# A graph network on one core: wider blocks of sums, counting on VectorE, batched waits, and ScalarE taking both halves of the transforms

## The chip, the core and the metric

One core of a Trainium2 chip runs the whole program in one launch. The metric is device microseconds of one execution. The kernel before takes 2224.28 us in the median of 3 runs (2221.99 to 2227.12).

TensorE multiplies matrices into PSUM, which has eight banks of 2 KB per partition, so 512 float32 columns each. VectorE and ScalarE work on SBUF and PSUM. GpSimd here does little but issue indirect DMAs, which gather rows of a table in HBM by a list of indices. SyncE (SP) issues the other DMAs. The engines run their own instruction streams and meet at semaphores.

## What is computed

3125 nodes with 128 features, 53125 edges sorted by destination (17 per node on average, a loop on each node included), 8 kinds of edge. Three layers of a relational graph convolution with a mean per kind and destination, and then one GIN layer:

```python
def rgcn_conv(x, edge_index, edge_type, W, root, bias):
    out = x @ root + bias
    for r in range(8):
        mask = edge_type == r
        msg = where(mask[:, None], (x @ W[r])[src], 0)
        agg = segment_sum(msg, dst); cnt = segment_sum(mask, dst)
        out = out + agg / maximum(cnt, 1.0)[:, None]
    return out

h = maximum(layernorm(x), 0)
for l in 1..3: h = relu(rgcn_conv(h, edges, type, W[l], root[l], b[l]))
x = x + h
h0 = maximum(layernorm(x), 0)
h = h0 + segment_sum(h0[src], dst)
h = relu(h @ gin_W1 + gin_b1) @ gin_W2 + gin_b2
out = x + batchnorm(h) * gamma + beta + h0
```

## The kernel before

**Tables and gathers.** Nodes come in 25 blocks of 128 (the last holds 53). For each relational layer (L = 0, 1, 2) the features of a block, kept with features on the partitions in `xT`, are multiplied by the 8 relation matrices (`transform`, L263): two halves of four relations, each a matmul of 512 columns into a PSUM bank of its own (`ps_h`, four banks, so two blocks in flight). A float32 matmul shows as two passes in the trace. ScalarE copies half 0 and VectorE half 1 into one of three slots of `stage` (`evacuate`, L353), and SyncE stores the slot's halves into the table `h_table` in HBM (`store_rows`, L466). When a whole table is stored, GpSimd begins the layer: 416 tiles of 128 edges, and for each tile one indirect DMA that gathers the 128 rows by `idx` into one of 24 slots of `rows` (L581). Every eighth gather waits until the slots' former sums are done. Layer 3 (GIN) gathers rows of `xr_table`.

**Sums.** As edges are sorted, a tile's destinations lie in a window of 64 nodes, which starts at `start_of[t]`. VectorE builds a selection matrix per tile (`select`, L420: `iota == dst`, times `norm`, the reciprocal of the count), eight tiles deep, each waiting for the tile eight earlier. TensorE multiplies the gathered rows by it and adds into the block's sums in PSUM (`sum_tile`, L291: one matmul, two where the window crosses a block border). A block's sums are opened by the root term (`open_block`, L278) in one of two banks `ps_agg`. In layer 2 the operands are the other way round, so that sums come out with nodes on the partitions, and the selection is one or two blocks wide.

**Counts.** In layer 0 VectorE compares each tile's keys (destination and kind) with the keys of the tile and of 64 neighbours on each side (`match_tile`, L405, 256 columns), the neighbours' keys coming in `chunks` of 16 tiles by DMA. TensorE sums the matches over partitions (`count_tile`, L308, three or four small matmuls into `ps_cnt`), and VectorE takes reciprocals per eight tiles.

**Closing a block.** In layers 0 and 1 ScalarE applies bias and ReLU (`close_rel`, L361) into `xT`, then copies half 0 of the block's next transform; its transforms come 3 and 5 tiles behind its last sum, VectorE's copy 10, the store 16. In layer 2 VectorE adds the sums to `x_rows` (`close_residual`), takes mean and variance, ScalarE and VectorE normalise (`close_ln`, `close_rstd`, `close_keep`), and SyncE stores `xr_rows`. In layer 3 ScalarE and TensorE run the two GIN matmuls per block (`close_gin`, `gin_first`, `gin_second`). All engines take their work in the order written in their stream; a block whose lags reach past tile 415 is finished behind the loop over tiles.

**Start.** SyncE loads, VectorE takes the statistics of x, TensorE turns blocks by fours, and layer 0's table is made in groups of four blocks (`table0`). Behind the third group (`BRANCH`) all engines read a flag: where the edges' order breaks the windows (`LOW`, `HIGH`), a slow general path is taken instead (`Else`). ScalarE's `table0` asks for the statistics of the group three ahead before its copies; VectorE takes them behind its copies of the group before. The tail normalises over nodes, turns blocks back on TensorE and stores the output.

## Time and profile before

| | kernel before |
|---|---|
| median of 3 runs, us | 2224.28 (2221.99 to 2227.12) |
| profiled execution, us | 2224.65 |
| its span, first to last instruction, us | 2222.6 |
| TensorE matmul busy, us | 1722.7 (78%) |
| VectorE busy, us | 734.1 (33%) |
| ScalarE busy, us | 121.6 (5%) |
| GpSimd busy, us | 1580.0 (71%) |
| TensorE's mean granted clock, of 2.4 GHz | 0.556 |

The profile is one execution. Times are microseconds from the start of its span. PE is TensorE, DVE VectorE, ACT ScalarE, POOL GpSimd, SPq the queue in which SyncE issues DMAs; L581 is line 581. The granted clock is a share of 2.4 GHz, so 0.50 is 1.2 GHz. The chain of waits follows the work that ended last backwards, at each step to what released it; "issue" is time in which the engine waited for nothing that the profile shows. The timeline lists instructions in order of time, equal ones merged with their number, and in brackets the idle time ahead of them and what ended it.

### The profile page before, as it was taken

The page shows a single profiled execution, that of the slowest core. Times are in us where ns is not written, and L with a number is a line of the kernel's source. Part 1 is how long each engine was busy: PE and PEld are TensorE (multiplying, and loading weights), DVE is VectorE, ACT ScalarE, POOL GpSimd, SP SyncE. Part 2 cuts the span into 40 slices and gives each one's busy share as a digit, 9 for nine tenths or more (in the row PEclk, how much of TensorE's full clock was granted, in tenths as well). Part 3 has the DMA queues.
Part 4 walks back from the last instruction along what each step waited for, and adds up shares of the span by engine and source line. Part 5 has one row for each costly group of instructions (what it writes and reads, how often), then busy time and mean ns, then how long its engine had stood idle before and what let it go on. Part 6 is the DMA issues. An engine that isn't in the chain of part 4 may idle for free.

```text
span 2222.6 us, 21659 instructions
## 1 busy us (share of the span) xinstructions
PE 1722.7 (78%) x6818; PEld 1344.4 (60%) x6818; DVE 734.1 (33%) x2494; ACT 121.6 (5%) x276; POOL 1580.0 (71%) x1671
## 2 busy tenths in 40 slices
PE   4799999899968787777767777677776777777776
PEld 2477777777746666656645555555554665666654
DVE  5544454444422222222223333333332222222222
ACT  2100000000000000000000000000000000000001
POOL 0377777777767777777757777777776777777774
PEclk9755555555555555555556565565565555555555
DMA  6544443444222222222322222222221222222222
GB/s 220 204 122 131 137 138 116 137 142 136 77 73 81 73 81 74 80 82 71 82 70 56 56 55 57 56 55 56 56 56 49 53 53 52 54 53 53 53 53 62
DMA packets 94625, 186.94 MB, mean 84 GB/s; under 512 B 31138, under 2 KB 45358, under 8 KB 91182
## 3 DMA queue, kind: packets, MB, share of 16 engines
q0 software_dynamic: 53248, 109.16, 19.6%
q1 hardware_dynamic: 41262, 76.33, 9.9%
q8 instruction: 62, 1.02, 0.2%
q14 instruction: 53, 0.43, 0.1%
HBM read 142.59 MB, written 42.77 MB: 83 GB/s over the span
## 4 chain that ended last, share of the span: by engine, by line
POOL 46%; issue 16%; DMA 6%; PE 5%; DVE 0%; ACT 0%; DVEq 0%; POOLq 0%
POOL rows L581 46%; DMA rows<-h_table,idx 4%; PE ps_agg L303 3%; DMA rows<-xr_table,src_i 2%; PE ps_h L274 1%; PE ps_agg L300 1%; DMA h_table<-stage 0%; PE ps_h L930 0%; PE ps_agg L286 0%; ACT sel L662 0%; PE ps_agg L285 0%; PE ps_agg L283 0%; PE ps_agg L289 0%; DMA xr_table<-xr_rows 0%; DVE stage L358 0%
## 5 line engine op out<-in xcount | busy, mean ns | idle before, releaser
L581 POOL DMA_INDIRECT rows<-h_table,idx x1248 | 1183.3, 948 | 483.7 <-issue 376.9
L303 PE MATMUL ps_agg<-sel,rows 128*128 128x64 f32 (+16 forms) x3648 | 1031.3, 408 | 284.2 <-DMA rows<-h_table,idx 136.6
L303 PEld LDWEIGHTS ps_agg<-sel,rows 128*128 128x128 f32 x3648 | 876.7, 317 | 502.8 <-DMA rows<-h_table,idx 229.7
L581 POOL DMA_INDIRECT rows<-xr_table,src_i x416 | 393.0, 945 | 133.7 <-issue 120.7
L300 PE MATMUL ps_agg<-rows,sel 128*128 128x128 f32 x1216 | 349.3, 431 | 147.1 <-DMA rows<-h_table,idx 125.3
L300 PEld LDWEIGHTS ps_agg<-rows,sel 128*128 128x128 f32 x1216 | 258.7, 291 | 236.0 <-DMA rows<-h_table,idx 229.1
L435 DVE TENSOR_SCALAR sel<-iota,dst_f,norm 128x64 f32<-128x64 f32 x832 | 264.8, 331 | 305.7 <-PE ps_agg L303 304.7
L430 DVE TENSOR_SCALAR sel<-iota,dst_f,norm 128x128 f32<-128x128 f32 (+1 forms) x416 | 159.0, 385 | 333.8 <-PE ps_agg L300 333.0
L274 PE MATMUL ps_h<-w_all,xT 128*128 128x512 f32 x300 | 244.5, 936 | 8.8 <-ACT stage L358 5.6
L438 DVE TENSOR_SCALAR sel<-iota,dst_f 128x64 f32<-128x64 f32 x416 | 109.5, 265 | 399.9 <-PE ps_agg L303 399.8
L412 DVE TENSOR_SCALAR match<-chunks,key_f 128x256 bf16<-128x256 f32 x416 | 150.4, 363 | 0.0
L358 DVE COPY stage<-ps_h 128x512 f32<-128x512 f32 x75 | 51.7, 690 | 291.5 <-PE ps_h L274 288.2
L317 PEld LDWEIGHTS ps_cnt<-ones_b,match 128*128 128x128 bf16 x414 | 109.7, 265 | 0.2
L274 PEld LDWEIGHTS ps_h<-w_all,xT 128*128 128x128 f32 x300 | 72.0, 281 | 37.1 <-issue 27.2
L324 PE MATMUL ps_cnt<-ones_b,match 128*64 128x1 bf16 x415 | 88.3, 213 | 0.0
L322 PE MATMUL ps_cnt<-ones_b,match 128*64 128x1 bf16 x415 | 87.4, 211 | 0.0
L317 PE MATMUL ps_cnt<-ones_b,match 128*128 128x1 bf16 x414 | 83.0, 200 | 0.0
L322 PEld LDWEIGHTS ps_cnt<-ones_b,match 128*64 128x64 bf16 x415 | 52.1, 126 | 28.5
L363 ACT ACTIVATE xT<-ps_agg,vecs 128x128 f32<-128x128 f32 x50 | 18.4, 368 | 782.8 <-PE ps_agg L303 782.8
L358 ACT COPY stage<-ps_h 128x512 f32<-128x512 f32 x75 | 43.6, 586 | 253.4 <-PE ps_h L274 250.6
L324 PEld LDWEIGHTS ps_cnt<-ones_b,match 128*64 128x64 bf16 x415 | 53.1, 128 | 0.0
L283 PE MATMUL ps_agg<-xT,w_all 128*128 128x128 f32 x100 | 37.6, 480 | 10.9 <-DMA rows<-h_table,idx 10.9
(79 smaller groups left out, 354.6 us busy)
## 6 DMA issues: line engine op xcount, KB each, us to landing
h_table<-stage SPq DMA_DIRECT2D x150, 256.0 KB
chunks<-key_rows SPq DMA_DIRECT2D x26, 1088.0 KB, 6.0
rows<-h_table,idx POOLq DMA_INDIRECT x1248, 2.5
rows<-xr_table,src_i POOLq DMA_INDIRECT x416, 2.5
xr_table<-xr_rows SPq DMA_DIRECT2D x25, 64.0 KB, 1.9
x_rows<-in_x SPq DMA_DIRECT2D x6, 256.0 KB, 5.3
w_all<-in_W SPq DMA_DIRECT2D x3, 512.0 KB, 8.4
out<-xr_rows SPq DMA_DIRECT2D x6, 256.0 KB
```

The costliest lines, as they stand in the source:

```text
L274: nc.tensor.matmul(ps_h[2 * (H % 2) + half][:], xT[:, block_of(b)], w_all[:, L, 4 * half:4 * half + 4, :].rearrange("p r o -> p (r o)"), s ...
L300: mm = nc.tensor.matmul(psum[:, 0:P], sel[:, G % SELS, P * n:P * n + P], rows[:, G % SLOTS, :], start=False, stop=(t == last[b]))
L303: mm = nc.tensor.matmul(psum[:, in_block:in_block + width], rows[:, G % SLOTS, :], sel[:, G % SELS, in_window:in_window + width], start=Fa ...
L317: nc.tensor.matmul(psum[:, c:c + 1], mine[:, HALO:HALO + P], ones_b[:], start=True, stop=False)
L322: mm = nc.tensor.matmul(high, match[:, (t + 1) % MATCHES, 0:HALO], ones_b[:], start=False, stop=True)
L324: mm = nc.tensor.matmul(low, match[:, (t - 1) % MATCHES, HALO + P:2 * P], ones_b[:], start=False, stop=True)
L358: copy(stage[:, H % STAGES, 512 * half:512 * half + 512], ps_h[2 * (H % 2) + half][:]).then_inc((s_evA, s_evD)[half], 1)
L412: nc.vector.tensor_scalar(match[:, t % MATCHES, :], chunks[:, c % 2, at:at + 2 * P], key_f[:, t:t + 1], None, ALU.is_equal).then_inc(s_mat ...
L430: nc.vector.tensor_scalar(sel[:, G % SELS, 0:width], iota[:, P * b:P * b + width], dst, norm[:, t:t + 1], ALU.is_equal, ALU.mult).then_inc ...
L435: nc.vector.tensor_scalar(sel[:, G % SELS, 0:SPAN], here, dst, norm[:, t:t + 1], ALU.is_equal, ALU.mult).then_inc(s_sel, 1)
L438: nc.vector.tensor_scalar(sel[:, G % SELS, 0:SPAN], here, dst, None, ALU.is_equal).then_inc(s_sel, 1)
L581: pool.indirect_dma_start(rows[:, slot, :], None, table, bass.IndirectOffsetOnAxis(ap=column, axis=0)).then_inc(landed, 16)
```

## The change

- Sums stand four blocks to a bank (`SUM_BLOCKS`: 4, 4, 4, 4, 4, 3, 1, 1), in three banks; a window crosses a border only between such spans. Closing, normalising and the GIN matmuls go by spans. Layer 2 sums like the others; ScalarE closes the span (`close_hid`) and TensorE turns it back (`turn_back`) before VectorE's residual.
- The windows of a batch of eight tiles start at fixed steps of 7 nodes, so the gate's upper limit falls from 596 to 528.
- Counts: VectorE reduces the eight match matrices of a batch over their columns (`count_batch`); TensorE counts nothing.
- 32 slots of rows and 32 selections of 64 columns. VectorE selects eight tiles behind one wait; TensorE waits for selections and signals sums once per eight tiles.
- `ps_h` has three banks, through which the halves rotate. Layer 0's halves are copied as before; in later layers ScalarE copies both. The halves of a span's blocks follow each other by three tiles.
- The third bias is loaded as a column. SyncE orders chunk loads and stores of layer 1's table by hand.

```diff
-SLOTS = 24
+SLOTS = 32
 BATCH = 8
-SELS = 8
...
+SELS = 32
...
+SUM_BLOCKS = (4, 4, 4, 4, 4, 3, 1, 1)
+BANKS = 3
+H_BANKS = 3
...
+    start_of = [P * (t - t % BATCH) // DEG - LEAD + STEP * (t % BATCH) for t in range(TILES)]
...
+    def turn_of(b, half):
+
+        k = sums_with[b]
+        return last[k] + 3 + 3 * (2 * (b - span_of[k][0]) + half)
...
+        def half_bank(L, b, half):
+            return ps_h[(2 * table_of(L, b) + half) % H_BANKS]
...
-            if H >= 2:
-                pe.wait_ge((s_evA, s_evD)[half], H - 1)
-            nc.tensor.matmul(ps_h[2 * (H % 2) + half][:], xT[:, block_of(b)],
+            earlier = 2 * table_of(L, b) + half - H_BANKS
+            if earlier >= 0:
+                pe.wait_ge((s_evA, s_evD)[earlier % 2], earlier // 2 + 1)
+            nc.tensor.matmul(half_bank(L, b, half)[:], xT[:, block_of(b)],
...
         def sum_tile(pe, L, t):
             G = TILES * L + t
+            if G % BATCH == 0:
+                pe.wait_ge(s_sel, G // BATCH + 1)
             pe.wait_ge(s_row[G % SLOTS], 16 * (G // SLOTS + 1))
...
+            for k, at, in_window, width in pieces(t):
+                if t == first[k]:
+                    open_sums(pe, L, k)
+                mm = nc.tensor.matmul(sums_of(L, k)[:, at:at + width], rows[:, G % SLOTS, :],
+                                      sel[:, G % SELS, in_window:in_window + width], start=False, stop=(t == last[k]))
+                if t == last[k] and k < SUMS - 1:
+                    mm.then_inc(s_sums, 1)
+            if t % BATCH == BATCH - 1:
+                mm.then_inc(s_mm, 1)
+
+        def turn_back(pe, k):
+
+            pe.wait_ge(s_close, SUMS * LAST_REL + k + 1)
...
+            for n in range(SUM_BLOCKS[k]):
+                mm = nc.tensor.transpose(ps_h[k % H_BANKS][:, P * n:P * n + P], hid[:, k % 2, P * n:P * n + P], ident[:])
+            mm.then_inc(s_hturn, 1)
...
+        def scalar_layer(act, L, fast):
+            for k in range(SUMS):
+                if L < LAST_REL:
+                    close_rel(act, L, k, fast)
+                    for b in range(*span_of[k]):
+                        evacuate(act, nc.scalar.copy, L + 1, b, 0)
+                        evacuate(act, nc.scalar.copy, L + 1, b, 1)
+                elif L == LAST_REL:
+                    close_hid(act, k, fast)
+                    close_ln(act, k)
+                else:
+                    close_agg(act, k, fast)
+                    close_gin(act, k)
...
+        def count_batch(dve, g):
...
+            for n in range(BATCH):
+                at = P * (BATCH * g % CHUNK + n)
+                done = nc.vector.tensor_scalar(match[:, n, :], chunks[:, c % 2, at:at + 2 * P],
+                                               key_f[:, BATCH * g + n:BATCH * g + n + 1], None, ALU.is_equal)
+            done.then_inc(s_match, 1)
+            dve.wait_ge(s_match, g + 1)
+            nc.vector.reduce_sum(count[:, g % 2, :], match[:], AXIS_X).then_inc(s_count, 1)
+            dve.wait_ge(s_count, g + 1)
+            nc.vector.reciprocal(norm[:, BATCH * g:BATCH * g + BATCH], count[:, g % 2, :]).then_inc(s_norm, 1)
+
+        def select(dve, L, g):
+
+            B = TILES // BATCH * L + g
+            if B >= SELS // BATCH:
+                dve.wait_ge(s_mm, B - SELS // BATCH + 1)
+            if L == 0:
+                dve.wait_ge(s_norm, g + 1)
+            for t in range(BATCH * g, BATCH * g + BATCH):
...
+        def close_residual(dve, k):
+            b0, b1 = span_of[k]
+            dve.wait_ge(s_hturn, k + 1)
...
+                for c in range(2, CHUNKS):
+                    sp.wait_ge(s_match, CHUNK // BATCH * (c - 1))
+                    load_chunk(sp, c)
+                    for b in range(BLOCKS):
+                        if CHUNK * (c - 3) <= turn_of(b, 1) < CHUNK * (c - 2):
+                            store_rows(sp, 1, b)
...
                         if G % BATCH == 0 and G >= SLOTS:
-                            pool.wait_ge(s_mm, G + BATCH - SLOTS)
+                            pool.wait_ge(s_mm, (G + BATCH - SLOTS) // BATCH)
...
+                    for g in range(TILES // BATCH):
+                        if L == 0 and g == 0:
+                            count_batch(dve, 0)
+                        select(dve, L, g)
+                        if L == 0 and g + 1 < TILES // BATCH:
+                            count_batch(dve, g + 1)
...
                 for L in range(LAYERS):
                     for t in range(TILES):
                         sum_tile(pe, L, t)
-                        if L == 0 and t + AHEAD - CNT_LAG < TILES:
-                            count_tile(pe, t + AHEAD - CNT_LAG)
```

## Rows read from the trace of the kernel before

**Rows 1.** The page's chain that ended last, shares of the span by engine.
```profile
POOL 46%; issue 16%; DMA 6%; PE 5%; DVE 0%; ACT 0%; DVEq 0%; POOLq 0%
```
**Rows 2.** GpSimd's timeline (start, us, engine, line): each layer's first and last gather.
```profile
87.39 1.18 POOL L581 DMA_INDIRECT rows<-h_table,idx  x1 [82.53 <-DMA h_table<-stage]
...
608.47 0.94 POOL L581 DMA_INDIRECT rows<-h_table,idx  x1 [0.30 <-issue]
619.45 0.94 POOL L581 DMA_INDIRECT rows<-h_table,idx  x1 [10.04 <-issue]
...
1137.76 0.94 POOL L581 DMA_INDIRECT rows<-h_table,idx  x1 [0.30 <-issue]
1149.04 0.94 POOL L581 DMA_INDIRECT rows<-h_table,idx  x1 [10.34 <-DMA h_table<-stage]
1151.69 0.94 POOL L581 DMA_INDIRECT rows<-h_table,idx  x1 [1.72 <-issue]
...
1671.01 0.94 POOL L581 DMA_INDIRECT rows<-h_table,idx  x1 [0.30 <-issue]
1679.23 0.94 POOL L581 DMA_INDIRECT rows<-xr_table,src_i  x1 [7.28 <-DMA xr_table<-xr_rows]
...
2197.75 0.94 POOL L581 DMA_INDIRECT rows<-xr_table,src_i  x1 [0.30 <-issue]
```
**Rows 3.** Timeline of all engines in the start, transforms and copies.
```profile
39.34 0.59 ACT L358 COPY stage<-ps_h 128x512 f32<-128x512 f32 x1 [2.80 <-DMA h_table<-stage]
...
47.85 3.60 PE L274 MATMUL ps_h<-w_all,xT 128*128 128x512 f32 x8
...
52.18 3.67 PE L274 MATMUL ps_h<-w_all,xT 128*128 128x512 f32 x8 [0.72 <-ACT stage L358]
```
**Rows 4.** Timeline from layer 0 to layer 1.
```profile
610.19 2.02 PE L274 MATMUL ps_h<-w_all,xT 128*128 128x512 f32 x2
...
612.47 3.52 PE L274 MATMUL ps_h<-w_all,xT 128*128 128x512 f32 x6
612.73 0.37 ACT L363 ACTIVATE xT<-ps_agg,vecs 128x128 f32<-128x128 f32 x1
...
614.30 0.69 DVE L358 COPY stage<-ps_h 128x512 f32<-128x512 f32 x1 [11.82 <-PE ps_h L274]
...
616.74 0.32 SPq L473 DMA_DIRECT2D h_table<-stage  x1
```
**Rows 5.** Table by stretch: PE, PEld, DVE, ACT, POOL busy (instructions), PEclk, DMA, GB/s.
```profile
612.00:617.00 5.00, 3.98 (x9) 1.82 (x8) 1.67 (x4) 1.44 (x3) 0.00 (x0) 0.81 0.36 134
```
**Rows 6.** Timeline from layer 2 to layer 3.
```profile
1674.51 0.80 PE L300 MATMUL ps_agg<-rows,sel 128*128 128x128 f32 x2 [1.09 <-DMA rows<-h_table,idx]
1675.34 0.29 DVE L443 SCALAR_TENSOR_TENSOR x_rows<-ps_agg,x_rows 128x128 f32<-128x128 f32 x1 [3.13 <-PE ps_agg L300]
```
**Rows 7.** Groups by line and shape: busy us, mean ns of one, idle before.
```profile
L435 DVE TENSOR_SCALAR sel<-iota,dst_f,norm 128x64 f32<-128x64 f32 x832 | 264.8, 331 | 305.7 <-PE ps_agg L303 304.7 <-DVE norm L417 0.2
L412 DVE TENSOR_SCALAR match<-chunks,key_f 128x256 bf16<-128x256 f32 x416 | 150.4, 363 | 0.0
L358 ACT COPY stage<-ps_h 128x512 f32<-128x512 f32 x75 | 43.6, 586 | 253.4 <-PE ps_h L274 250.6 <-DMA h_table<-stage 2.8
L930 PE MATMUL ps_h<-ident,sel 128*128 128x128 f32 x25 | 5.1, 357 | 7.2 <-ACT sel L662 7.1
L702 DVE TENSOR_REDUCE small<-rows 128x1 f32<-128x1664 f32 x1 | 1.9, 1879 | 0.0
L818 DVE BATCH_NORM_AGGREGATE small<-bn 128x2 f32<-128x150 f32 x1 | 0.8, 831 | 3.1 <-issue 3.1
```
**Rows 8.** Timeline in layer 2: a gather beside a VectorE add.
```profile
1610.75 0.94 POOL L581 DMA_INDIRECT rows<-h_table,idx  x1 [0.30 <-issue]
...
1611.97 0.28 DVE L459 TENSOR_TENSOR x_rows<-x_rows,xr_rows 128x128 f32<-128x128 f32 x1
1612.00 1.08 POOL L581 DMA_INDIRECT rows<-h_table,idx  x1 [0.30 <-issue]
```

More of the change, by code:

```diff
@@ L48, in plan @@
     assert (blocks - 1) * per_block < tiles <= blocks * per_block
-    assert tiles % CHUNK == 0 and edges == per_block * nodes
+    assert tiles % CHUNK == 0 and edges == per_block * nodes and sum(SUM_BLOCKS) == blocks
     return tiles, blocks, per_block
@@ L178, in gnn_kernel @@
         s_match = sem("s_match")
[L179 removed]
+        s_count = sem("s_count")
         s_norm = sem("s_norm")
@@ new lines, in close_ln @@
+        def close_ln(act, k):
+            b0, b1 = span_of[k]
+            act.wait_ge(s_mv, GROUPS + k + 1)
+            nc.scalar.activation(ln_sd[:, b0:b1], ln_mv[:, b0:b1, 1], ACT.Sqrt, bias=vecs[:, 7:8]).then_inc(s_sd, 1)
+            act.wait_ge(s_nm, k + 1)
+            for b in range(b0, b1):
+                done = nc.scalar.activation(xr_rows[:, b, :], x_rows[:, b, :], ACT.Relu, bias=ln_nm[:, b:b + 1],
+                                            scale=ln_rs[:, b:b + 1])
+            done.then_inc(s_xr, 1)
@@ new lines, in _ @@
+                    for g in range(TILES // BATCH):
[4 more added lines that the diff above has]
+                            count_batch(dve, g + 1)
+                        for k in range(SUMS):
+                            if L == LAST_REL:
+                                if behind(last[k] + 4, g):
+                                    close_residual(dve, k)
+                                if behind(last[k] + 8, g):
+                                    close_rstd(dve, k)
+                                if behind(last[k] + 16, g):
+                                    close_keep(dve, k)
+                            elif L == GIN and behind(last[k] + 24, g):
+                                close_stats(dve, k)
@@ new lines, in _ @@
+                    for k in range(SUMS):
+                        if L == LAST_REL:
+                            if late(last[k] + 4):
+                                close_residual(dve, k)
+                            if late(last[k] + 8):
+                                close_rstd(dve, k)
+                            if late(last[k] + 16):
+                                close_keep(dve, k)
+                        elif L == GIN and late(last[k] + 24):
+                            close_stats(dve, k)
@@ L866, in _ @@
                     table0(g)
-                for t in range(AHEAD - CNT_LAG):
-                    count_tile(pe, t)
                 for L in range(LAYERS):
@@ new lines, in _ @@
+                        for k in range(SUMS):
+                            if L == LAST_REL and last[k] + 3 == t:
+                                turn_back(pe, k)
+                            if L == GIN and last[k] + 3 == t:
+                                gin_first(pe, k)
+                            if L == GIN and last[k] + 7 == t:
+                                gin_second(pe, k)
+                    if L < LAST_REL:
+                        for b in range(BLOCKS):
+                            for half in range(2):
+                                if turn_of(b, half) >= TILES:
+                                    transform(pe, L + 1, b, half)
@@ L895, in _ @@
+                    for k in range(SUMS):
+                        if L == LAST_REL and last[k] + 3 >= TILES:
+                            turn_back(pe, k)
+                        if L == GIN and last[k] + 3 >= TILES:
+                            gin_first(pe, k)
+                        if L == GIN and last[k] + 7 >= TILES:
+                            gin_second(pe, k)
             with pe.Else():
```

495 lines of the change are left out of this document (197 added, 298 removed).

## The prediction

> **What bounds the kernel now.** I read the page's chain of waits first: GpSimd's gathers (L581) and the "issue" gaps between them make 62% of it, TensorE 5%, VectorE 0% [rows 1]. So the busy shares of TensorE and VectorE decide nothing by themselves. The second view is GpSimd's timeline, where I looked for two things: how even the gathers of a layer are, and how long GpSimd stands between two layers. Layer 0 runs from its first gather at 87.39 us to its last at 608.47, so 521.08 us; layer 1 518.31; layer 2 521.97, of which one step of 2.65 us behind its first gather; layer 3 518.52 [rows 2]. With 415 steps the best layer gives 518.31 / 415 = 1.249 us per gather. The four layers make 2079.9 us. The rest of the span of 2222.6 us is 87.4 before the first gather, gaps of 11.0, 11.3 and 8.2 us between the layers, and 24.9 behind the last gather [rows 2].
>
> The change leaves all 1664 gathers as they are. It can act on three things only: what a layer has over the best one (2.8 + 3.7 + 0.2 = 6.6 us), the time to the first gather, and the hand-overs and the tail. I take them in turn, against the profiled execution's 2224.65 us (2.05 us lie outside its span). That run is 0.37 us above the median of 2224.28, and I take this off at the end.
>
> **Waits once per eight tiles.** GpSimd's wait every eight gathers is now on a batch 24 tiles back, 24 x 1.249 = 30 us. A row lands and is summed within some 4 us (layer 2's last gather starts at 1671.01, its sum ends at 1675.31 [rows 2, 6]), so nothing is gained or lost. VectorE's eight selects wait together and TensorE waits for eight at once, but VectorE is 24 to 32 tiles ahead: nothing.
>
> **Keys counted on VectorE.** TensorE loses three count matmuls per tile, which lay beside the gathers: no gain. VectorE gets one reduction of 2048 elements per eight tiles. The one reduction in the trace took 1879 ns for 1664 elements [rows 7], so 2.31 us. With eight matches at 363 ns, eight selects at 331 ns [rows 7] and some 0.2 us for the reciprocal, eight tiles cost 2.90 + 2.31 + 0.2 + 2.65 = 8.06 us, against 8 x 1.249 = 9.99 us of gathers. The cover is 1.9 us per eight tiles; each us beyond it would cost 52 us. Layer 0's first sum waits for the first batch, 8 us behind VectorE's last copy, while gathers fill 32 slots (40 us): nothing. On SyncE's queue the stores of layer 1's table now stand behind chunk loads that wait for counts. The first of them (block 0, due at tile 77) stands behind the count of tile 95, done 12 x 8.06 = 97 us after VectorE starts; tile 77 is there 78 x 1.249 = 97 us after the first gather. Level, and the next user of that staging slot comes 15 tiles later: nothing.
>
> **Collisions of gathers with VectorE.** A gather that opens just after a VectorE add of two SBUF operands began took 1.08 us where others of its stretch take 0.94 [rows 8]. That is what makes the excess of the layers. In layer 0 the 416 matches and 416 selects (289 us of VectorE by [rows 7]) go with 2.8 us, so 0.0097 us per us. These stay. In layers 1 and 3 the selects hardly collide now, since each follows TensorE tile by tile. In runs of eight they lie across about two gathers; at layer 0's rate, 416 x 331 ns = 138 us of selects cost 1.3 us per layer, so I add 1.3 to each. In layer 2 wide selects become narrow and 25 adds become 8 longer ones: I take -0.5. Sum +2.1. The bounds are wide: -6.6 if every excess goes, and +44 if two gathers per run lose the 0.14 us of [rows 8] in three layers (3 x 52 x 2 x 0.14). I stay by layer 0, the row with as dense a VectorE.
>
> **The start.** Half-table transforms now rotate through three PSUM banks, not four. At 47.85 us TensorE issues eight passes (four halves) in 3.60 us, fills the four banks, and stands until ScalarE's first copy frees one at 52.18 [rows 3]; by the code ScalarE itself waits there for VectorE's statistics, which follow VectorE's last copy of the group. With three banks the fourth half, not the fifth, starts at 52.18, so the group ends one half later, 3.67 / 4 = 0.92 us, and the next group's statistics move with it. This pattern stands three times before the branch. In the first, ScalarE waited 2.80 us for a store [rows 3], which hides 0.3 us. So 3 x 0.92 - 0.3 = +2.4. Behind the branch TensorE is the bound and the copies are prompt: nothing more, and the matches taken out of that stretch are worth nothing. Bounds: 0 (the stores set the pace) and 6 (all three halves at the low clock, 2.02 us [rows 4]).
>
> **The two hand-overs with a table.** Before, ScalarE copies first halves and VectorE second ones, and ScalarE closes the last block at 612.73, between its copies, so TensorE runs three halves in one train from 612.47 to 615.99 [rows 4]. Now ScalarE's queue is: copy of block 23's second half, close of block 24, then its two copies. The copy can start where VectorE's did, 614.30, and takes 0.59 [rows 4, 7]; the close takes 0.37 [rows 4], so 615.3; a half of 0.9, its copy beside the second half, and the last copy 0.59, which gives 617.8 with the waits between. The last store was issued at 616.74 [rows 4]: +1.1 each, +2.2 for two. TensorE was granted 0.81 of its full clock in this stretch [rows 5]. If it is at 1.2 GHz for the whole train, each of the two halves costs 2.02, not 0.9, and block 22's second half, which now falls at tile 412, adds 2.0: 1.1 + 2.2 + 2.0 = 5.3 each. If the denser train lifts the clock to 2.4 GHz earlier, it costs nothing. I take 1.1.
>
> **Layer 2 to 3.** Before, VectorE reads the last sums at 1675.34, at once behind TensorE's last pass [rows 6]. Now ScalarE closes them (0.37), TensorE turns them (0.36 [rows 7]), then VectorE goes on: +0.85 with the waits. ScalarE has to finish block 23's normalisation first, which now starts later by the same close and turn: some +0.6. Together +1.4, bounds 0.5 and 3.
>
> **The tail.** The last aggregate reads 48 elements, not 150; it took 0.83 us [rows 7]: -0.5, bounds -0.8 and 0. Three banks for the output are enough, as VectorE keeps pace there.
>
> **Sum.** 2.1 + 2.4 + 2.2 + 1.4 - 0.5 = +7.6 us: 2224.65 + 7.6 - 0.37 = 2231.9 us, 0.34% slower. The case's own bounds run from about 2226 to 2246.
>
> **Rivals.** (A) Not slower: the collisions go. A run of selects starts on TensorE's last tile of a batch, at a fixed phase to the gathers. If that phase lets the gathers open ahead of an operation, the excess of 6.6 goes instead of growing by 2.1: 2231.9 - 8.7 = 2223.2, no change; if the start is hidden by its stores too, 2220.8. For it: layer 3's 416 selects cost at most 0.2 us over layer 1 [rows 2]. Against it: layer 0 keeps a dense VectorE without a fixed phase. It decides where fewer than some 50 of the 1664 gathers lose 0.14 us (7 us).
>
> (B) The runs hold gathers each time: 44 - 2.1 more, 2274. For it: [rows 8]. Against it: in layer 0 matches and selects fill over half the time and yet cost 2.8 us. The Trainium skill (SBUF — State Buffer, "Who interferes with whom") says that VectorE in a two-port mode, or GpSimd, whichever issues first, holds the shared ports for its whole instruction and the other fully blocks. Taken at its word for every run, that speaks against this change and is this rival; layer 0's 2.8 us are far less than its 289 us of such operations would allow.
>
> (C) VectorE becomes layer 0's bound, or its reduction holds gathers: at twice the row's price a batch takes 10.4 us, 0.4 x 52 = 19 us more, 2251; if each reduction held a gather for 1.7 us, 88 us more, 2320. Only one reduction is in the trace, ahead of all gathers, so neither is excluded.
>
> That the fast branch is not taken would cost milliseconds; the gate is narrower now (deviations up to 528 instead of 596), but the inputs reach 244, so it has no chance.
>
> **How the numbers follow.** Forecast 0.66, A 0.22, B 0.08, C 0.04. The range takes in A's and the forecast's bounds and the cheaper part of B and C: 2221 to 2252. Some 0.2% (4.4 us) is about what a measurement of this kernel can tell from no change, so slower begins at 2228.7. Of the forecast 0.53 lies above it and 0.13 below; A gives 0.14 no change and 0.08 faster; B and C are slower. Faster 0.08, same 0.27, slower 0.65.
>
> **What would show it.** First gather near 89.8 us; layer lengths near 521.1, 519.6, 521.5 and 519.8; gaps of 12.1, 12.4 and 9.6; a tail of 24.4. A first gather at 87.4 refutes the start; a layer over 525 us shows B or C, and then the length of single gathers against the 0.94 of [rows 8] tells whether they were held or waited for sums. I am wrong if the layers' excess moves by more than the start and the hand-overs together, 6 us.

## The result and the profile after

The changed kernel takes 2317.64 us (median of 8 runs, 2311.37 to 2321.84), the kernel before beside it 2224.97: a ratio of 1.0416, 95% interval 1.0401 to 1.0431. It is slower, as forecast, but by 93 us and not by 7.6, far above the range. The profiled execution has a span of 2310.8 us. GpSimd's timeline of the kernel after, each layer's first and last gather, answers to [rows 2]:

```profile
91.14 1.10 POOL L628 DMA_INDIRECT rows<-h_table,idx  x1 [85.54 <-DMA h_table<-stage]
...
690.18 0.94 POOL L628 DMA_INDIRECT rows<-h_table,idx  x1 [0.30 <-issue]
704.54 0.94 POOL L628 DMA_INDIRECT rows<-h_table,idx  x1 [13.42 <-DMA h_table<-stage]
...
1222.85 0.94 POOL L628 DMA_INDIRECT rows<-h_table,idx  x1 [0.30 <-issue]
1237.79 0.94 POOL L628 DMA_INDIRECT rows<-h_table,idx  x1 [14.00 <-DMA h_table<-stage]
...
1758.45 0.94 POOL L628 DMA_INDIRECT rows<-h_table,idx  x1 [0.30 <-issue]
1767.51 0.99 POOL L628 DMA_INDIRECT rows<-xr_table,src_i  x1 [8.12 <-DMA xr_table<-xr_rows]
...
2286.10 0.94 POOL L628 DMA_INDIRECT rows<-xr_table,src_i  x1 [0.30 <-issue]
```

| stretch, us | before | forecast | after | moved |
|---|---|---|---|---|
| to the first gather | 87.39 | 89.8 | 91.14 | +3.75 |
| layer 0 | 521.08 | 521.1 | 599.04 | +77.96 |
| gap 0 to 1 | 10.98 | 12.1 | 14.36 | +3.38 |
| layer 1 | 518.31 | 519.6 | 518.31 | 0.00 |
| gap 1 to 2 | 11.28 | 12.4 | 14.94 | +3.66 |
| layer 2 | 521.97 | 521.5 | 520.66 | -1.31 |
| gap 2 to 3 | 8.22 | 9.6 | 9.06 | +0.84 |
| layer 3 | 518.52 | 519.8 | 518.59 | +0.07 |
| tail | 24.85 | 24.4 | 24.70 | -0.15 |

The moves add up to 88.2, the difference of the two spans (2310.8 - 2222.6). Layer 0 has 88% of it. What its gathers do stands in the groups of GpSimd's instructions in layer 0 (count, busy us, mean ns of one, idle before), the kernel before first and then the kernel after:

```profile
L581 POOL DMA_INDIRECT rows<-h_table,idx x416 | 395.5, 951 | 209.0 <-issue 122.8 <-DMA h_table<-stage 82.5 <-PE ps_agg L303 3.7
L628 POOL DMA_INDIRECT rows<-h_table,idx x416 | 473.5, 1138 | 212.0 <-issue 126.5 <-DMA h_table<-stage 85.5
```

187 ns more for each of 416 gathers are 78 us: the whole loss of the layer lies inside gathers, not in waits between them. The timelines of GpSimd and VectorE in one order of time, kernel after (start, us; x8 is a run of eight), show which; so do the like fences of the experiments below:

```profile
106.78 1.89 DVE L469 TENSOR_SCALAR sel<-iota,dst_f,norm 128x64 f32<-128x64 f32 x8
107.10 0.95 POOL L628 DMA_INDIRECT rows<-h_table,idx  x1 [0.30 <-issue]
108.35 2.53 POOL L628 DMA_INDIRECT rows<-h_table,idx  x1 [0.30 <-issue]
108.59 2.18 DVE L450 TENSOR_SCALAR match<-chunks,key_f 128x256 bf16<-128x256 f32 x8
110.80 2.29 DVE L454 TENSOR_REDUCE count<-match 128x8 f32<-128x2048 bf16 x1
111.19 0.94 POOL L628 DMA_INDIRECT rows<-h_table,idx  x1 [0.31 <-issue]
112.44 0.94 POOL L628 DMA_INDIRECT rows<-h_table,idx  x1 [0.30 <-issue]
```

Gathers inside the eight selects and inside the reduction keep their 0.94 us. The one at 108.35 meets the eight matches, takes 2.53 us and ends at 110.88, just behind the run's end at 110.77. In this trace 51 runs of matches lie within layer 0's gathers, and 47 of them hold one gather each, until 0.1 or 0.8 us behind the run's end. Beyond the usual 0.944 us the 47 take 80.6 us, so 1.7 us per held gather. Which gather is held goes by where it falls: all 47 began between 0.62 us ahead of the run's first match and 0.44 us behind it, and the 18 gathers that met a run but began outside that stretch took at most 0.95 us. VectorE itself is no bound here: selects, matches, reduction and reciprocal take 6.6 us of the 9.99 us that eight gathers need.

### The profile page after: what moved, and what is told of

Its sections match the earlier page's. It is cut to its first block, busy times and chain, and to the rows that moved or that the text cites. A ratio compares the mean times of both kernels' runs of the same rounds, so it can differ in the third digit from the quotient of the medians.

```text
span 2310.8 us, 13665 instructions
## 1 busy us (share of the span) xinstructions
PE 1423.0 (62%) x4287; PEld 1026.7 (44%) x4287; DVE 679.5 (29%) x2410; ACT 128.1 (6%) x232; POOL 1658.5 (72%) x1671
## 4 chain that ended last, share of the span: by engine, by line
POOL 70%; issue 22%; PE 4%; DMA 1%; DVE 1%; ACT 1%; SPq 0%; POOLq 0%; DVEq 0%; ACTq 0%
POOL rows L628 70%; PE ps_h L294 3%; PE ps_agg L320 1%; DMA rows<-h_table,idx 0%; DMA x_rows<-in_x 0%; DMA h_table<-stage 0%; DVE xr_rows L439 0%; DVE ln_stat L426 0%; PE ps_agg L957 0%; SPq L552 0%; DMA rows<-xr_table,src_i 0%; ACT stage L368 0%; DVE stage L368 0%; ACT sel L698 0%; DVE ln_mv L430 0%
## 5 line engine op out<-in xcount | busy, mean ns | idle before, releaser
L320 PE MATMUL ps_agg<-sel,rows 128*128 128x64 f32 (+15 forms) x3776 | 1136.4, 425 | 813.3 <-DMA rows<-h_table,idx 616.1
L628 POOL DMA_INDIRECT rows<-h_table,idx x1248 | 1261.4, 1011 | 492.3 <-issue 379.4
L320 PEld LDWEIGHTS ps_agg<-sel,rows 128*128 128x128 f32 x3776 | 924.5, 316 | 1165.6 <-DMA rows<-h_table,idx 732.5
L469 DVE TENSOR_SCALAR sel<-iota,dst_f,norm 128x64 f32<-128x64 f32 x1248 | 297.1, 335 | 1059.8 <-PE ps_agg L320 1059.4
L471 DVE TENSOR_SCALAR sel<-iota,dst_f 128x64 f32<-128x64 f32 x416 | 75.1, 278 | 407.0 <-PE ps_agg L320 407.0
L454 DVE TENSOR_REDUCE count<-match 128x8 f32<-128x2048 bf16 x52 | 118.9, 2286 | 1.8
L450 DVE TENSOR_SCALAR match<-chunks,key_f 128x256 bf16<-128x256 f32 x416 | 114.4, 347 | 0.0
L368 ACT COPY stage<-ps_h 128x512 f32<-128x512 f32 x125 | 72.8, 585 | 376.3 <-PE ps_h L294 369.5
L303 PE MATMUL ps_agg<-xT,w_all 128*128 128x512 f32 (+2 forms) x48 | 39.8, 933 | 19.5 <-issue 12.1
L368 DVE COPY stage<-ps_h 128x512 f32<-128x512 f32 x25 | 17.2, 688 | 31.7 <-PE ps_h L294 31.7
```

Source lines behind the costliest of these rows:

```text
L303: nc.tensor.matmul(psum, w_all[:, L, REL, :], xT[:, nodes_in(k)], start=True, stop=False)
L320: mm = nc.tensor.matmul(sums_of(L, k)[:, at:at + width], rows[:, G % SLOTS, :], sel[:, G % SELS, in_window:in_window + width], start=False ...
L368: copy(stage[:, H % STAGES, 512 * half:512 * half + 512], half_bank(L, b, half)[:]).then_inc((s_evA, s_evD)[half], 1)
L450: done = nc.vector.tensor_scalar(match[:, n, :], chunks[:, c % 2, at:at + 2 * P], key_f[:, BATCH * g + n:BATCH * g + n + 1], None, ALU.is_ ...
L454: nc.vector.reduce_sum(count[:, g % 2, :], match[:], AXIS_X).then_inc(s_count, 1)
L469: done = nc.vector.tensor_scalar(mine, here, dst, norm[:, t:t + 1], ALU.is_equal, ALU.mult)
```

## The experiments

Theory M: an unbroken run of matches holds the gather that it meets until the run ends. Rival R: the reduction, or VectorE's load, holds gathers or sums (the prediction's case C). The measured values of all runs stand in one table; "layer 0" is first to last gather in the one profiled execution of each, the time is a median, and the ratio is to the kernel before beside the same runs.

| run | layer 0, us | time, us | ratio (95%) |
|---|---|---|---|
| e1_alternate | 518.95 | 2235.34 | 1.0058 (1.0041 to 1.0074) |
| e2_two_sums | 608.41 | 2322.27 | 1.0446 (1.0425 to 1.0467) |
| e3_odd | 592.13 | 2304.59, one run | none |
| e5_before_runs | 519.33 | 2223.81 | 1.0002 (0.9992 to 1.0012) |
| e6_updates | 601.50 | 2315.30 | 1.0407 (1.0366 to 1.0447) |
| e7_waits | 599.50 | 2317.32 | 1.0416 (1.0383 to 1.0448) |
| e8_halves | 519.32 | 2235.71 | 1.0052 (1.0032 to 1.0072) |
| e9_before_bare | 520.16 | 2224.45 | 0.9994 (0.9983 to 1.0006) |
| e10_places | 588.84 | 2311.43 | 1.0386 (1.0309 to 1.0463) |
| e11_drain | 519.55 | 2237.46 | 1.0046 (1.0023 to 1.0068) |
| e12_before_sums | 520.49 | 2223.65 | 0.9987 (0.9976 to 0.9999) |
| e13_fours | 556.91 | 2274.73 | 1.0221 (1.0192 to 1.0251) |
| e14_before_behind | 596.85 | 2301.52 | 1.0350 (1.0331 to 1.0369) |
| e15_banks | 519.04 | 2231.72 | 1.0037 (1.0023 to 1.0050) |
| e16_vector | 519.14 | 2230.95 | 1.0029 (1.0018 to 1.0040) |
| e17_all | 519.12 | 2223.78 | 0.9997 (0.9988 to 1.0007) |

### First: the run or the reduction

e1, the matches between the selects:

```diff
             for t in range(BATCH * g, BATCH * g + BATCH):
...
+                if L == 0 and g + 1 < TILES // BATCH:
+                    match_one(dve, g + 1, t - BATCH * g)
...
-                            count_batch(dve, g + 1)
+                            sum_matches(dve, g + 1)
```

> The changed kernel with layer 0's matches of the next eight tiles set one by one between the selects of this eight (select, match, select, match), the same instructions in another order; the reduction and the reciprocal stay. Theory M (an unbroken run of eight 256-column matches holds the gather it meets until the run ends, 52 times about 1.5 us): layer 0 goes from 599 back to 521 to 524 us, the median to about 2241 us. Rival R (the reduction, or VectorE's load in layer 0, holds gathers or sums): layer 0 stays at 595 to 602 us, the median at 2312 to 2322.

Layer 0 came to 518.95 us, below that of the kernel before: the order of the same instructions is worth 80 us.

e2, a second reduction:

```diff
+            nc.vector.reduce_sum(spare[:], match[:], AXIS_X)
             nc.vector.reduce_sum(count[:, g % 2, :], match[:], AXIS_X).then_inc(s_count, 1)
```

> The changed kernel with layer 0's reduction of the matches made twice for each eight tiles, the first time into a spare tile. Some 2.3 us more of VectorE per eight tiles, 8.9 in all against 9.99 of gathers. Theory M (the run of matches holds the gathers, the reduction none): layer 0 stays at 595 to 605 us, the time within 6 us of 2317.6. Rival R (the reduction holds a gather for 1.5 us or so): layer 0 near 675 us, the time near 2395.

Layer 0 grew by 9.4 us, a little more than M allowed (3.4 above its bound), and not by the 76 of R. The reduction does not hold gathers: the 104 that lie inside reductions here took 0.945 us on average. The 9.4 us are held gathers again, 50 in place of 47 (89.9 us in place of 80.6). That number runs from 41 to 50 in the profiles that keep the order (e2, e3, e6, e7, e10), and the times of the kernel after alone lie 10 us apart, so the second reduction is not shown to cost anything.

e3, an odd number of columns:

```diff
-                done = nc.vector.tensor_scalar(match[:, n, :], chunks[:, c % 2, at:at + 2 * P],
+                done = nc.vector.tensor_scalar(match[:, n, 0:2 * P - 1], chunks[:, c % 2, at:at + 2 * P - 1],
```

> The changed kernel with matches and reduction over 255 of the 256 columns, the order kept; the last column of the window is left out, which changes no count where a tile's keys do not reach it. An odd number of columns is meant to take the matches out of VectorE's faster mode, which their duration would show (272 ns spacing in the run of the changed kernel). Theory M, if the mode is what holds a gather: layer 0 at 521 to 530 us, time near 2242. If their duration does not change, or if any long run of matches holds a gather in whatever mode: layer 0 at 595 to 625. Rival R (reduction): 595 to 602.

The mean of one match was 348 ns against 347, so nothing shows that the edit changed how the matches run, and layer 0 stayed long (592.13, with 43 gathers held). Whether a mode of VectorE matters stays open; it wasn't tried in another way.

e5, the runs put into the kernel before:

```diff
-                        if L == 0 and t + AHEAD < TILES:
-                            match_tile(dve, t + AHEAD)
+                        if L == 0 and t % NORM == 0 and t + AHEAD < TILES:
+                            for n in range(NORM):
+                                match_tile(dve, t + AHEAD + n)
```

> The kernel before with its 400 later matches issued in runs of eight, every eighth tile (34 buffers for matches in place of 18); counts stay on TensorE, there is no reduction in the loop. Theory M (the unbroken run of matches holds a gather): layer 0 from 521 to about 595 us, the median near 2300. Rival R (reduction, or VectorE's load): layer 0 stays at 521 to 524, the median at 2225 to 2228.

No change at all. So a run of matches by itself does not hold a gather, and theory M as it stood falls, though e1 shows that the run is needed. Something else of the change is needed with it.

### Second: bare operations, and their width

e6 and e7, an increment on each match, or a wait ahead of each that is met already:

```diff
+                if n < BATCH - 1:
+                    done.then_inc(s_one, 1)
```

```diff
+                dve.wait_ge(s_idx, 1)
                 done = nc.vector.tensor_scalar(match[:, n, :], chunks[:, c % 2, at:at + 2 * P],
```

> The changed kernel, its order kept; each of the eight matches now increments a semaphore of its own, which nobody waits for. In the kernel before with runs of eight (e5) every match had such an increment and a wait, and its layer 0 took 519.3 us. Theory U (a run holds a gather only where its operations stand bare, with neither increment nor wait between them): layer 0 from 599 to 519 to 523 us, the time to about 2237 us. Rival W (the increment plays no part; e5 differs by its waits, or by selects that wait for TensorE): layer 0 stays near 599, the time near 2318.

> The changed kernel, its order kept; each of the eight matches now waits on a semaphore whose value was reached long before, without an increment. If a wait opens the run as theory U has it: layer 0 at 519 to 523 us, the time near 2237. If only the increment opens it, or neither does: layer 0 near 599, the time near 2318.

Neither did anything (601.50 and 599.50). e9, the kernel before with the runs bare:

```diff
+        def match_run(dve, t):
...
+            for n in range(NORM):
...
+            done.then_inc(s_match, NORM)
```

> The kernel before with its 400 later matches in runs of eight as in e5, but bare: one wait ahead of the run and one increment of eight behind it. Theory U: layer 0 from 519 us to 570 to 600 us (50 runs, 1.0 to 1.6 us each), the time to 2273 to 2303. Rival W (what the change adds beside the run, its reduction or its waits once per eight tiles, is needed): layer 0 at 519 to 524, the time near 2225.

520.16: theory U falls on both sides. The timeline of e9 shows how a run that does not hold looks:

```profile
305.21 0.27 DVE L447 TENSOR_SCALAR sel<-iota,dst_f,norm 128x64 f32<-128x64 f32 x1
305.40 2.61 DVE L423 TENSOR_SCALAR match<-chunks,key_f 128x256 bf16<-128x256 f32 x8
305.71 0.94 POOL L593 DMA_INDIRECT rows<-h_table,idx  x1 [0.30 <-issue]
306.96 0.94 POOL L593 DMA_INDIRECT rows<-h_table,idx  x1 [0.30 <-issue]
```

Here two gathers keep their 0.94 us and VectorE's run is 2.61 us long, not 2.18: VectorE pays 0.43 us itself. Single matches of this run, from the same timeline, show where:

```profile
305.95 0.34 DVE L423 TENSOR_SCALAR match<-chunks,key_f 128x256 bf16<-128x256 f32 x1
...
306.22 0.55 DVE L423 TENSOR_SCALAR match<-chunks,key_f 128x256 bf16<-128x256 f32 x1
...
307.47 0.55 DVE L423 TENSOR_SCALAR match<-chunks,key_f 128x256 bf16<-128x256 f32 x1
```

Two matches take 0.55 us in place of 0.34, and each of them ends 0.12 us behind a gather. In the kernel after the run keeps its 2.18 us and the gather pays.

e8, each match as two of 128 columns:

```diff
-                done = nc.vector.tensor_scalar(match[:, n, :], chunks[:, c % 2, at:at + 2 * P],
+                for h in range(2):
+                    done = nc.vector.tensor_scalar(match[:, n, P * h:P * h + P],
+                                                   chunks[:, c % 2, at + P * h:at + P * h + P],
```

> The changed kernel with each match made as two operations of 128 columns, so a bare run of 16 in place of 8. The runs of bare selects (64 columns, 224 ns apart) held no gather, the bare matches (256 columns, 262 ns apart; one column less made them 1 ns shorter) did. Theory F (what holds a gather is a run whose columns fill VectorE without a gap): 128 columns are shorter than the 224 ns that an operation takes at least, so gaps stand between them, and layer 0 goes to 519 to 525 us, the time to 2237 to 2243. Rival (any bare run of matches holds, as long as it lasts): the run lasts 3.6 us, the gather it meets loses 2.5 to 3.4 us, layer 0 at 630 to 690 us, the time at 2350 to 2410.

519.32: sixteen narrow matches in a row, longer in all than eight wide ones, hold nothing. Timeline of e8:

```profile
305.90 1.88 DVE L471 TENSOR_SCALAR sel<-iota,dst_f,norm 128x64 f32<-128x64 f32 x8 [5.19 <-PE ps_agg L320]
307.08 0.95 POOL L630 DMA_INDIRECT rows<-h_table,idx  x1 [0.30 <-issue]
307.70 3.40 DVE L451 TENSOR_SCALAR match<-chunks,key_f 128x128 bf16<-128x128 f32 x16
308.34 0.94 POOL L630 DMA_INDIRECT rows<-h_table,idx  x1 [0.30 <-issue]
309.59 0.94 POOL L630 DMA_INDIRECT rows<-h_table,idx  x1 [0.30 <-issue]
```

So the width counts; the reason that theory F gave for it (columns that fill VectorE without a gap) is not shown by this.

### Third: places, what stands ahead, or the reduction behind

e10 (places), e11 (an empty engine ahead of the run) and e12 (a reduction behind the runs of e9):

```diff
-        match = sb("match", [P, BATCH, 2 * P], BF16)
+        match = sb("match", [P, 4 * BATCH, 2 * P], BF16)
...
+            M = BATCH * (g % 4)
```

```diff
+            if g:
+                dve.wait_ge(s_sel, g)
             for n in range(BATCH):
                 at = P * (BATCH * g % CHUNK + n)
```

```diff
             done.then_inc(s_match, NORM)
+            dve.wait_ge(s_match, t + NORM)
+            nc.vector.reduce_sum(spare[:], match[:, t % MATCHES:t % MATCHES + NORM, :], AXIS_X)
```

> The changed kernel, its order kept; the matches rotate through 32 buffers in place of 8 (as many as in the runs of e5 and e9, which held no gather), which also moves every later tile in SBUF, the gathers' index columns among them. Theory A (where the operands lie decides whether a gather is held): layer 0 from 599 to 519 to 525 us, the time near 2237. Theories D (VectorE has come ahead of its queue in an unbroken stretch of bare operations) and S (a reduction stands behind the run): layer 0 near 599, the time near 2318.

> The changed kernel; ahead of each run of eight matches VectorE waits until its own eight selects have ended, so the run begins on an empty engine. Theory D: layer 0 from 599 to 519 to 530 us, the time near 2240. Theories A and S: layer 0 near 599, the time near 2318.

> The kernel before with bare runs of eight matches as in e9 (32 buffers) and behind each run a reduction of it into a spare tile, which waits for the run and which nobody reads. Theory S: layer 0 from 519 to 570 to 600 us, the time to 2275 to 2305. Theories A and D: layer 0 at 519 to 525, the time near 2225; a few us more if the selects, only eight tiles ahead here, come late behind the reduction.

e10 still holds gathers (588.84; 41 are held in place of 47, for 70.2 us in place of 80.6, which is the whole difference to the kernel after), e12 holds none, and e11 gives all of it back with one wait: 519.55. Timeline of e11, where the run begins 0.03 us behind the selects' end and gathers pass inside it; it is 2.38 us long, so VectorE pays again:

```profile
306.83 1.93 DVE L471 TENSOR_SCALAR sel<-iota,dst_f,norm 128x64 f32<-128x64 f32 x8 [5.86 <-PE ps_agg L320]
308.08 0.94 POOL L630 DMA_INDIRECT rows<-h_table,idx  x1 [0.30 <-issue]
308.79 2.38 DVE L452 TENSOR_SCALAR match<-chunks,key_f 128x256 bf16<-128x256 f32 x8
309.33 0.94 POOL L630 DMA_INDIRECT rows<-h_table,idx  x1 [0.30 <-issue]
310.58 0.94 POOL L630 DMA_INDIRECT rows<-h_table,idx  x1 [0.31 <-issue]
```

Theory D stands, with a limit: the matches hold a gather where a long enough stretch of operations stands unbroken ahead of them. An engine that has not run empty is not enough by itself. In e9 the run begins at 305.40, before the select ahead of it has ended (305.21 + 0.27), and holds nothing; but only that select and a reciprocal stand unbroken ahead of it, 0.31 us, against eight selects and 1.8 us in the kernel after.

e7 too has a wait directly ahead of the run, but one that was met long before; e11's is one that VectorE has to stand for (0.04 to 0.11 us without an operation). Nor is it where the gathers fall: 43 gathers of e9 and 42 of e11 began in the stretch about the run's first match in which the kernel after holds every one, and none of them took over 1.11 us.

e13, in fours:

```diff
+                if L == 0 and g + 1 < TILES // BATCH and t % 4 == 3:
+                    for n in range(t - BATCH * g - 3, t - BATCH * g + 1):
+                        match_one(dve, g + 1, n)
```

> The changed kernel with layer 0's order changed to four selects, four matches, four selects, four matches, all bare. Alternating one by one (e1) held nothing, runs of eight hold 1.5 to 2.1 us each. If a gather is held until the run ends whatever its length: 104 runs of 1.1 us, the gathers that meet them (about nine in ten) lose 0.4 to 0.7 us, layer 0 at 555 to 585 us, the time at 2272 to 2305. If four are too few to hold: layer 0 at 519 to 525, the time near 2237.

556.91: runs of four hold too, on average (556.91 - 518.95) / 104 = 0.36 us each. The first four of each eight matches, with four selects unbroken ahead of them (0.9 us), hold a gather in 15 of 51 cases; the second four, with eleven or twelve operations ahead (2.6 to 3.0 us), in 42 of 51. It is not for want of gathers: one began about the first match in 40 and 48 of the cases. Timeline of e13:

```profile
300.68 1.14 DVE L449 TENSOR_SCALAR match<-chunks,key_f 128x256 bf16<-128x256 f32 x4
301.09 1.53 POOL L634 DMA_INDIRECT rows<-h_table,idx  x1 [0.30 <-issue]
301.73 0.98 DVE L471 TENSOR_SCALAR sel<-iota,dst_f,norm 128x64 f32<-128x64 f32 x4
302.62 1.13 DVE L449 TENSOR_SCALAR match<-chunks,key_f 128x256 bf16<-128x256 f32 x4
302.93 1.63 POOL L634 DMA_INDIRECT rows<-h_table,idx  x1 [0.30 <-issue]
```

### Fourth: the loss made in the kernel before, and the smaller terms

e14, e9 with eight operations of a select's form ahead of each run:

```diff
             for n in range(NORM):
+                nc.vector.tensor_scalar(spare[:, n, :], iota[:, 0:SPAN], dst_f[:, t + n:t + n + 1], key_f[:, t + n:t + n + 1],
+                                        ALU.is_equal, ALU.mult)
+            for n in range(NORM):
                 at = P * (t % CHUNK + n)
```

> The kernel before with bare runs of eight matches as in e9, and ahead of each run, behind the wait, eight bare operations of a select's form (64 columns) into a spare tile that nobody reads; so the matches stand at the end of a bare stretch of 16, as in the changed kernel. Theory D (a gather is held where the matches follow bare operations with no wait between that empties the engine): layer 0 from 519 to 575 to 605 us, the time to 2280 to 2310. If D is not the whole cause: layer 0 at 519 to 525, the time near 2225.

596.85 and 2301.52 us: the kernel before, with eight operations that nobody needs, loses what the change loses. Timeline of e14; the same run as in e9, now 2.18 us long with a gather of 2.44 us:

```profile
305.29 1.88 DVE L423 TENSOR_SCALAR spare<-iota,dst_f,key_f 128x64 f32<-128x64 f32 x8
305.67 0.96 POOL L597 DMA_INDIRECT rows<-h_table,idx  x1 [0.30 <-issue]
306.94 2.44 POOL L597 DMA_INDIRECT rows<-h_table,idx  x1 [0.30 <-issue]
307.08 2.18 DVE L427 TENSOR_SCALAR match<-chunks,key_f 128x256 bf16<-128x256 f32 x8
```

e15, e1 with a fourth bank for the transforms:

```diff
-H_BANKS = 3
+H_BANKS = 4
...
-        ps_any = [bank("ps_any0"), bank("ps_any1")]
+        ps_any = [bank("ps_any")] * 2
```

> e1 (matches and selects alternating, 2235.3 us) with four PSUM banks for the transforms in place of three; the key transposes and the total share one bank for it. The prediction gave the third bank's loss 3 x 0.92 - 0.3 = 2.4 us in the start. If that is the start's loss: first gather from 90.1 to 87.2 to 88.2 us, the time to 2232.3 to 2233.5. If the loss is elsewhere (stores, the longer constants): first gather at 89.5 to 90.5, the time near 2235. The two hand-overs stay as long as in e1, 16.2 and 17.3 us, or lose up to 1 us each.

The first gather came at 86.15 us, earlier than expected. Two things are in it. The timeline of TensorE's transforms in the start, kernel after:

```profile
34.60 6.93 PE L294 MATMUL ps_h<-w_all,xT 128*128 128x512 f32 x10 [4.16 <-ACT stage L368]
...
63.37 8.76 PE L294 MATMUL ps_h<-w_all,xT 128*128 128x512 f32 x16 [3.28 <-issue]
```

and in e15:

```profile
34.40 5.37 PE L294 MATMUL ps_h<-w_all,xT 128*128 128x512 f32 x8 [3.93 <-ACT stage L368]
...
60.02 7.11 PE L294 MATMUL ps_h<-w_all,xT 128*128 128x512 f32 x16 [3.26 <-issue]
```

Between the two rows lie 28.77 us after and 25.62 in e15; in e1, with three banks, 28.09, and in the kernel before 25.70. So the third bank costs 2.5 to 3.1 us. The sixteen passes behind it ran 1.65 us faster in e15, by the clock: granted 1.00 from 62 to 64 us (2.4 GHz), where e17, with the same banks, was granted 0.50 (1.2 GHz) and began its gathers at 89.66.

e16 (VectorE copies again for the last two blocks) and e17 (e15, e16 and closer halves together):

```diff
+        def by_vector(L, b, half):
+            return L > 0 and half == 1 and sums_with[b] >= SUMS - 2
...
-                        evacuate(act, nc.scalar.copy, L + 1, b, 1)
+                        if not by_vector(L + 1, b, 1):
+                            evacuate(act, nc.scalar.copy, L + 1, b, 1)
```

```diff
-        return last[k] + 3 + 3 * (2 * (b - span_of[k][0]) + half)
+        step = 2 if k == SUMS - 3 else 3
+        return last[k] + 3 + step * (2 * (b - span_of[k][0]) + half)
```

> e1 with the second halves of the last two blocks (23 and 24) of the later tables copied by VectorE again, so that ScalarE closes block 24 without waiting for block 23's second half; three banks, TensorE's order kept. If ScalarE's queue makes the hand-over long: some 1 us off each of the two gaps (16.2 and 17.3 us), 15.2 and 16.3, the time near 2233.4. If TensorE's backlog of halves at 1.2 GHz makes it (2.02 us each): within 0.4 us of e1 in each gap, the time near 2235.

> e1 with four banks (e15), VectorE's copies (e16) and the halves of blocks 20 to 22 two tiles apart in place of three, so that block 22's second half falls at tile 407 in place of 412. If a backlog of halves on TensorE makes the hand-overs long: gaps at 11 to 13 us, first gather near 87.7, the time at 2222 to 2228, no longer slower than before. If not: gaps at 14.5 to 16.5 us, the time at 2230 to 2233.

The gaps with a table are 16.17 and 17.26 us in e1, 13.98 and 14.79 in e16, 11.87 and 12.15 in e17. To see why, the hand-over of the kernel after, timeline, which answers to [rows 4]:

```profile
691.02 2.02 PE L294 MATMUL ps_h<-w_all,xT 128*128 128x512 f32 x2
...
693.56 0.37 ACT L373 ACTIVATE xT<-ps_agg,vecs 128x128 f32<-128x128 f32 x1
...
693.99 2.08 PE L294 MATMUL ps_h<-w_all,xT 128*128 128x512 f32 x2 [0.20 <-ACT xT L373]
...
696.17 2.02 PE L294 MATMUL ps_h<-w_all,xT 128*128 128x512 f32 x2
...
698.72 0.37 ACT L373 ACTIVATE xT<-ps_agg,vecs 128x128 f32<-128x128 f32 x1
...
699.14 1.98 PE L294 MATMUL ps_h<-w_all,xT 128*128 128x512 f32 x4 [0.94 <-ACT xT L373]
...
701.77 0.32 SPq L516 DMA_DIRECT2D h_table<-stage  x1
```

The pass at 691.02 is block 22's second half (tile 412). It puts block 23's first half 3.81 us behind the last gather's start, where it stood 1.72 behind it [rows 2, 4]. Then TensorE stands 0.94 us for ScalarE, which closes block 24 only behind its copy. In e16 that stop is gone (one train of three halves), in e17 the late half too:

```profile
610.64 2.02 PE L306 MATMUL ps_h<-w_all,xT 128*128 128x512 f32 x2
...
612.78 4.38 PE L306 MATMUL ps_h<-w_all,xT 128*128 128x512 f32 x6
```

That is e17's train, 1.86 us behind its last gather. The clock of the kernel after in these stretches, table by stretch as in [rows 5]:

```profile
691.00:694.00 3.00, 2.80 (x9) 1.58 (x8) 0.00 (x0) 0.85 (x2) 0.13 (x1) 0.50 0.42 102
694.00:697.00 3.00, 3.00 (x5) 1.59 (x6) 0.58 (x3) 0.58 (x1) 0.00 (x0) 0.50 0.23 87
697.00:702.00 5.00, 3.18 (x6) 0.68 (x4) 1.30 (x6) 2.02 (x4) 0.00 (x0) 0.88 0.33 126
```

e16 gave back 2.2 and 2.5 us against e1, where 1 was expected for the queue alone. But the same hand-over code comes in two lengths, by the clock: 14.36 and 14.94 us in the kernel after, whose last four passes took 1.98 us, and 16.17 and 17.26 in e1, whose clock stayed at 0.50 until 620 us and whose last four took 3.78; e8, with that code too, has 13.92 and 17.19. e16's gaps are like the short ones, so the profiles do not show that the copies by themselves shorten a gap. All executions of e16 were faster than all of e1 (at most 2232.64 us against at least 2234.09); how much of that is the queue and how much the clock that an unbroken train may have brought is not separated. e17's gaps lie 2 us or more below the short ones too.

e17 takes 2223.78 us, ratio 0.9997 (0.9988 to 1.0007): no longer slower, and not faster. With the loss of layer 0, the third bank and the hand-overs mended, what is left of the change is worth nothing that can be measured, as the bound of the gathers would have it.

## Why the prediction was wrong, step by step

**The bound** held: the same 1664 gathers set the pace, and layer 1 takes 518.31 us in both kernels, layer 3 518.52 and 518.59.

**Waits once per eight tiles, and VectorE's load:** right as to waits and load. Eight tiles cost VectorE 6.6 us (forecast 8.06 without the overlap of neighbouring operations), the reduction 2.29 (forecast 2.31), and only layer 0's first sum waits for counts. What the step did not see is that without a wait per tile the eight selects become one unbroken stretch, which the next step needed.

**Collisions: this step failed.** It said of layer 0's 289 us of matches and selects: "These stay." The amount stayed, the order did not. Before, matches and selects alternated and each was tied to TensorE's pace; after, eight bare selects are followed by eight bare matches, and a gather that begins about the first match waits to the last one's end: +78 us (e1 and e11 take it away, e14 makes it in the kernel before). The rate of 0.0097 us per us was taken from one order and carried to another, and the step looked for danger at the selects, which by themselves are harmless: layers 1 and 3 came to 518.31 and 518.59 where 1.3 us more was forecast for each. Layer 2 gained 1.3, forecast 0.5.

**The upper bound** of that step, +44, was built from the 0.14 us of [rows 8], the price of one operation. That a hold could last over a microsecond stood only in rival C, as "each reduction held a gather for 1.7 us, 88 us more, 2320". That its price came near (1.5 us, 2317.64) is luck, for its instruction was wrong: e2's second reduction lengthened layer 0 by 9 us, not 76, and the 52 gathers that lie inside reductions in the kernel after take 0.946 us on average. By the Trainium skill (SBUF — State Buffer, "Who interferes with whom") a reduction on this chip never contends with GpSimd; the trace agrees, by these 52.

**Rival B** (runs of selects hold gathers) fell as to its place: every layer has these runs, and layers 1 and 3 lost nothing by them. The rule of the Trainium skill named beside it (SBUF — State Buffer, "Who interferes with whom"), that whichever of the two issues first holds the shared ports for its whole instruction and the other blocks, fits e9 in part: the match at 306.22 ends only behind the gather that began ahead of it, but the match at 305.95 lies wholly inside the same gather and takes its usual 0.34 us. In the kernel after the gather waits for up to eight instructions, which is more than the rule says. There the measurement decides.

**The start:** +3.75 against +2.4, inside its bounds. The third bank is most of it: 28.77 - 25.70 = 3.07 us. The other 0.7 lie ahead of it: TensorE's train resumed at 34.60, not 33.87, and it did so at 34.26 to 34.87 in e1, e11, e15 and e17 too; in e12, a form of the kernel before, it was 34.16. That was not traced to a cause.

**The hand-overs:** +3.4 and +3.7 against 1.1 each. Both terms of the dear end were real (block 22's late half, halves at 2.02 us); the cheap end was taken because [rows 5] showed a granted clock of 0.81, and after the change it was 0.50 until 697 us. With the clock low to the end (e1) it is 5.2 and 6.0, at and beyond the end of 5.3.

**Layer 2 to 3** +0.84 against +1.4, **the tail** -0.15 against -0.5: right in direction, small.

**The test named for it worked:** "a layer over 525 us shows B or C, and then the length of single gathers" is how the held gathers were found.

## What to carry to other kernels

A stretch of wide VectorE operations is not priced by its sum of microseconds: beside GpSimd's gathers ask what stands directly ahead of it and how long VectorE has then run without a stop, for eight 256-column matches behind eight selects cost 1.5 us of gather time per run, and the same eight cost nothing alternating with the selects, cut to 128 columns, or behind one wait that lets VectorE run empty. When waits are batched, look at each queue that then runs without a stop, since a wait per tile may have been what let another engine in. And where a term has a dear end that hangs on TensorE's clock, ask whether the change itself lowers or delays the lift.

## What had not been expected of the hardware

- The same eight matches either give way (single matches stretch from 0.34 to 0.55 us and the run from 2.18 to 2.61, the gathers keep 0.94) or do not (2.18 us, the gather takes 2.53). What decides is how long VectorE has run without a stop just ahead (two operations or 0.31 us hold nothing in e9, four or 0.9 us hold some in e13, eight or 1.8 us nearly always in the kernel after, and a stop behind the eight undoes it in e11), how wide the operations are (e8), and, where a run holds, whether the gather begins about its first match. Increments on each match, or waits already met, do not matter (e6, e7), nor does the place of the operands (e10). What of that stretch counts, its time or its number of operations, what width is the limit, and what in the chip does it stay open.
- The start of kernels with the same four banks differs by 3.5 us (first gather at 86.15 in e15, 89.66 in e17), 2.9 of them in the sixteen passes (7.11 us against 9.98): in the table by stretch the clock granted to TensorE between 62 and 64 us is 1.00 in the one and 0.50 in the other.
